# A graph network on one core: the row count of the edge scatters, the register reads of a matrix build, and where its weighted row sums are taken

## The chip, the cores and the metric

The kernel runs on one core of a Trainium2 chip. Its time is the device time of one execution in microseconds (us). Before the change it is 9042.87 us, the median of 3 runs (9040.23 to 9046.14).

## The reference

Four layers of a graph network run over N = 6250 nodes with D = 128 features and E = 100000 edges, each followed by a residual sum and a layer norm. The edges come sorted by `dst`; `edge_attr` has 64 numbers for each edge.

```python
def reference(x, src, dst, edge_attr_64, edge_weight, ...weights):
    x = _layernorm(x + mlp(relu(appnp(x, src, dst))))        # two hops over the edges
    x = _layernorm(x + hypergraph(x, node_idx=src, he_idx=dst))
    x = _layernorm(x + spmm(vals=edge_weight, rows=src, cols=dst))
    x = _layernorm(x + edge_attention(x, src, dst, edge_attr_64))
```

Two lines of the hypergraph layer matter here:

```python
        d_v = segment_sum(hyperedge_weight[he_idx], node_idx, num_segments=num_nodes)
        he_feat = segment_sum(x_prime[node_idx], he_idx, num_segments=num_he)
```

The kernel builds the matrix counts[node, hyperedge] (how many edges join the two) once, so that the second line and the one after it become matrix products, and the first one becomes a row sum of counts weighted with the hyperedges' weights. The attention layer takes a softmax over all edges and needs each edge's attributes beside the other edges of the same `src`.

## The kernel before

Edges lie on 128 partitions in NT = 784 columns. 100000 is not 128 x 784: partition 127 has only 432 of its columns filled. The kernel sorts the edges by `src` into NB = 49 buckets of 128 nodes, in a table `bucketed_edges` in HBM, with rows of 64 attributes, weight, dst, src and one spare number. Most layers then work from that table. A phase of the program (`phase`) is one block for all engines with its own semaphores, and a barrier for all engines closes it, so nothing of a phase runs beside the next one.

`bucket_starts` computes for each edge its row in the sorted table (`m.rank`, preset to zero at L690 and filled bucket by bucket by a predicated copy).

`bucket_edges` writes the table. It walks over the 784 columns in NI = 49 turns of U = 16. A turn has four quarters of four columns. For a quarter SP loads the attributes of its edges (L725) into `edge_rows`; ScalarE copies the row numbers into `idx` (as integers) and weight, dst and src into `edge_rows`; then POOL issues four indirect DMAs (L765), one for each column, which write the rows to the places that `idx` tells. SP and ScalarE may refill a quarter when its four scatters of the turn before have landed. Beside that VectorE and TensorE count, for each source node, the edges whose hyperedge lies past the last one. Since partition 127 ends in turn 27 (SPLIT = 27), both SP and POOL have two loops: one with 128 partitions for turns 0 to 26, and one with 127 for turns 27 to 48. POOL waits for the row numbers, the attributes and the three copies of a quarter before it issues the quarter's scatters; each engine issues its DMAs in the order in which they are written.

`build_counts` builds counts for one bucket of 128 nodes at a time, in NK = 5 pieces of KB = 512 hyperedges, so 49 x 5 = 245 lists of edge tiles. All the engines walk over buckets in the same order (`walk`). For each pair of tiles VectorE makes two one-hot matrices for each tile, source (128 columns, L1145) and destination (512 columns, L1147), in two buffers each, and TensorE multiplies them into the piece's PSUM bank (L1123). Where a list starts and how long it is is known only at run time: VectorE and TensorE each read three numbers into registers for each list (`tiles`, L1077 to L1081: first tile, pairs, pairs before it). TensorE opens and closes a bank with a matmul of zeros (L1117, L1124). ScalarE copies each closed bank into `rows[e]`, one of two buffers (L1103); SP stores the bucket (L1087). One bucket later VectorE multiplies the rows with the weights `hwrow` and sums each row, in one instruction (`late`, L1150 to L1154). The semaphore `emptied` counts the copied banks, `weighed` the row sums, `stored` the stores.

Of the kernel before, what the change touches and what calls it, by code (L numbers as in the profile page):

```python
# [13 lines left out]
P = 128  # L14
# [29 lines left out]
NK, KB = 5, 512  # L44
KW = NK * KB
SPLIT = (E - (P - 1) * NT) // U
CR = 3
UM = 12
GM = UM // G
# [29 lines left out]
def hold(eng, sem, value):  # L79

    eng.wait_ge(sem, value)
    eng.nop(nofuse=True)
# [579 lines left out]
def bucket_starts(nc, m):  # L662


    with phase(nc, "starts", "dve cnt_in_psum ends ends_in_psum ranked") as (S, block):
        @block.vector
        def _(v):
# [19 lines left out]
            v.wait_ge(S["ends_in_psum"], 2)  # L687
            step(V.tensor_copy(m.bstart[0:NB, :], m.ps[0:NB, 3, 0:1]))
            step(V.tensor_copy(m.endp[0:NB, :], m.ps[0:NB, 2, 0:1]))
            step(V.memset(m.rank[:, :], 0.0))  # L690
            mask = m.tabs[:, 0:NT]
            with v.Fori(0, NB) as i:
                b = bass.ds(i, 1)
# [17 lines left out]
def bucket_edges(nc, m, a):  # L711
# [5 lines left out]
    with phase(nc, "bucket", f"attr*{NQ} meta*{NQ} idx_ready scattered*{U} ready used_half weighed dve started") as (S, block):  # L717
# [37 lines left out]

        @block.gpsimd
        def _(pool):
            for first, end, n in ((0, SPLIT, P), (SPLIT, NI, P - 1)):
                with pool.Fori(first, end) as i:
                    for q in range(NQ):  # L760
                        hold(pool, S["idx_ready"], i * 2 + q // 2 + 1)
                        hold(pool, S["attr"][q], i * 16 + 16)
                        hold(pool, S["meta"][q], i * 3 + 3)
                        for k in range(QT * q, QT * q + QT):
                            nc.gpsimd.indirect_dma_start(a.bucketed, bass.IndirectOffsetOnAxis(m.idx[0:n, k:k + 1], 0),  # L765
                                                         m.erow[0:n, k, :], None).then_inc(S["scattered"][k], 16)

        @block.vector
        def _(v):
# [282 lines left out]
def build_counts(nc, m, a):  # L1052
# [6 lines left out]
    iotaI = m.hid[:, :, :].rearrange("p t d -> p (t d)").bitcast(I32)[:, 0:KB]  # L1059
    iotaK = m.junk[:, :, :].rearrange("p t d -> p (t d)").bitcast(FP16)[:, 0:KB]  # L1060
    zeros = m.zerob[:, 0:1].to_broadcast([P, KB])
    with phase(nc, "build", "iota dve ready used summed emptied stored*2 weighed degree root") as (S, block):

        def walk(eng, body, late=None):

            body(0, 0, 0)
            with eng.Fori(0, (NB - 1) // 2) as i:
                body(eng.snap(i * 2 + 1), 1, i)
                if late:
                    late(eng.snap(i * 2), 0)  # L1070
                body(eng.snap(i * 2 + 2), 0, i + 1)
                if late:
                    late(eng.snap(i * 2 + 1), 1)
            if late:
                late(NB - 1, 0)

        def tiles(eng, b, k):  # L1077

            at = b * (3 * NK) + 3 * k
            return [eng.value_load(m.startI[0:1, bass.ds(at + c, 1)], min_val=least, max_val=most)  # L1080
                    for c, least, most in ((0, 0, BT - 1), (1, 1, BT // 2 + 1), (2, 0, NK * (BT + NB)))]  # L1081

        @block.sync
        def _(sp):
# [8 lines left out]
        def _(pool):  # L1093
            nc.gpsimd.iota(iotaI, pattern=[[1, KB]], base=0, channel_multiplier=0).then_inc(S["iota"], 1)

        @block.scalar
        def _(act):
            def body(b, e, u):
                act.wait_ge(S["stored"][e], u * 16 + 16)
                act.wait_ge(S["weighed"], b + 1)  # L1100
                for k in range(NK):
                    act.wait_ge(S["summed"], b * NK + k + 1)
                    nc.scalar.copy(rows[e][:, k * KB:(k + 1) * KB], m.ps[:, k, :]).then_inc(S["emptied"], 1)  # L1103
            walk(act, body)
            act.wait_ge(S["degree"], 1)
            nc.scalar.activation(m.dv[:, :], m.dv[:, :], ACT.Sqrt).then_inc(S["root"], 1)

        @block.tensor
        def _(pe):
            T = nc.tensor  # L1110
            pe.sem_inc(S["used"], 2)
            pe.sem_inc(S["emptied"], NK)

            def body(b, e, u):
                for k in range(NK):
                    pe.wait_ge(S["emptied"], b * NK + k + 1)
                    T.matmul(m.ps[:, k, :], m.zerob[:, :], zeros, start=True, stop=False)  # L1117
                    lo, n, before = tiles(pe, b, k)
                    with pe.Fori(0, n) as j:
                        c = pe.snap((before + j) * 2)  # L1120
                        for h in range(2):
                            pe.wait_ge(S["ready"], c + (h + 1))
                            T.matmul(m.ps[:, k, :], ohs[h], ohd[h], start=False, stop=False).then_inc(S["used"], 1)  # L1123
                    T.matmul(m.ps[:, k, :], m.zerob[:, :], zeros, start=False, stop=True).then_inc(S["summed"], 1)  # L1124
            walk(pe, body)

        @block.vector
        def _(v):
            V, step = nc.vector, chain(v, S["dve"])
            v.sem_inc(S["weighed"], 2)  # L1130
            v.sem_inc(S["stored"][0], 16)
            v.sem_inc(S["stored"][1], 16)
            step(V.tensor_scalar(m.bF[:, :], m.iota[:, 0:NB], -float(P), None, ALU.mult))
            v.wait_ge(S["iota"], 1)
            step(V.tensor_copy(iotaK, iotaI))

            def body(b, e, u):
                for k in range(NK):
                    lo, n, before = tiles(v, b, k)
                    with v.Fori(0, n) as j:  # L1140
                        c = v.snap((before + j) * 2)
                        t = v.snap(nc.s_assert_within(lo + j * 2, 0, BT, skip_runtime_bounds_check_because="a list ends at the last tile"))
                        for h in range(2):
                            v.wait_ge(S["used"], c + (h + 1))
                            V.tensor_scalar(ohs[h], m.iotab[:, :], m.meta[:, bass.ds(t + h, 1), 2], m.bF[:, bass.ds(b, 1)],  # L1145
                                            ALU.subtract, ALU.is_equal)
                            V.tensor_scalar(ohd[h], iotaK, m.meta[:, bass.ds(t + h, 1), 1], -float(k * KB),  # L1147
                                            ALU.subtract, ALU.is_equal).then_inc(S["ready"], 1)

            def late(b, e):  # L1150
                v.wait_ge(S["emptied"], b * NK + 2 * NK)
                v.wait_ge(S["weighed"], b + 2)
                V.scalar_tensor_tensor(product, rows[e], 1.0, m.hwrow[:, :], ALU.mult, ALU.mult,
                                       accum_out=m.dv[:, bass.ds(b, 1)]).then_inc(S["weighed"], 1)  # L1154
            walk(v, body, late)
            v.wait_ge(S["weighed"], NB + 2)
            step(V.scalar_tensor_tensor(m.dv[:, :], m.chi[:, :], m.hwrow[:, M - 1:M], m.dv[:, :], ALU.mult, ALU.add))
            V.tensor_scalar(m.dv[:, :], m.dv[:, :], 1.0, None, ALU.max).then_inc(S["degree"], 1)
            v.wait_ge(S["root"], 1)
            step(V.reciprocal(m.dv[:, :], m.dv[:, :]))  # L1160
# [329 lines left out]
def gnn_kernel(nc, x, src, dst, attr, ew, w1, b1, w2, b2, hw, W, b, Wh, bh, Wn, bn, we, ft, ftb, out):  # L1490
    with ExitStack() as ctx, nc.allow_non_contiguous_dma(reason="2400 hyperedge weights"):
# [7 lines left out]
        a.table = nc.dram_tensor("node_table", (NP, D), FP32).ap()  # L1499
        a.table2 = nc.dram_tensor("node_table_xq", (NP, 2 * D), FP32).ap()  # L1500
        a.counts = nc.dram_tensor("edge_counts", (NP, KW), FP32).ap()
        a.bucketed = nc.dram_tensor("bucketed_edges", (BT * P, ROW), FP32).ap()
        m = Names()
        m.x, m.t = sb("x_nodes", [P, NB, D]), sb("t_nodes", [P, NB, D])
        m.agg, m.side = sb("agg", [P, AW]), sb("side_rows", [P, AW])
# [222 lines left out]
```

## Time and profile before

| stretch of the span (us) | what runs | length (us) | PE | DVE | ACT | POOL | granted clock |
|---|---|---|---|---|---|---|---|
| 0 to 594 | loading, degrees, row numbers | 594 | 152 | 445 | 5 | 8 | 1.00 |
| 594 to 1252 | bucketing, turns 0 to 26 | 658 | 225 | 168 | 52 | 425 | 1.00 |
| 1252 to 2272 | bucketing, turns 27 to 48 | 1020 | 128 | 143 | 37 | 901 | 1.00 |
| 2272 to 2410 | tile lists | 138 | 23 | 53 | 0 | 0 | 0.84 |
| 2410 to 3797 | matrix build | 1387 | 733 | 688 | 144 | 1 | 0.50 |
| 3797 to 9060 | the four layers | 5263 | 2941 | 2001 | 949 | 2697 | 0.68 |

The engines' columns are busy time in us. The profiled execution took 9061.97 us; its span, from the first to the last instruction, is 9060.2 us, at a mean granted clock of 0.735. No engine is busy throughout, and the stages have different limits, so each is to be read for itself. In rows of the trace PE is TensorE, DVE is VectorE, ACT is ScalarE, POOL is GpSimd and SP the engine that issues most loads and stores; a q behind the name (DVEq, SPq) means the engine's sequencer, which reads registers, branches and issues DMAs, and whose work is not in the busy time.

### The profile page before, as it was taken

How to read it: one execution, taken by the hardware profiler on the slowest of the kernel's cores; microseconds unless marked ns; L12 is line 12 of the kernel's file. 1: busy time of each engine (PE TensorE's matmuls, PEld its weight loads, DVE VectorE, ACT ScalarE, POOL GpSimd, SP SyncE). 2: the span in 40 equal slices, each digit the busy share in tenths (PEclk: the TensorE clock that was granted, in tenths of full speed). 3: DMA queues.
4: the chain of work that ended last, by engine and by line, in shares of the span. 5: the costliest groups of instructions: out<-in, count | busy, mean ns of one | idle time of the engine just before them, and what ended most of it. 6: DMA issues, size and time to landing. Idle time of an engine off the chain costs nothing. (4 is left out here: it accounts for less than half of the span.)

```text
span 9060.2 us, 106767 instructions
## 1 busy us (share of the span) xinstructions
PE 4201.5 (46%) x16675; PEld 2695.8 (30%) x16676; DVE 3497.8 (39%) x11583; ACT 1186.8 (13%) x4245; POOL 4031.6 (44%) x3613
## 2 busy tenths in 40 slices
PE   2413351000255555575876655543333335666665
PEld 1213351000011111143443333322223224665653
DVE  5862251000344454412123111133333354666666
ACT  0000000000011111000001000010000014444443
POOL 0026678888000000164650166646666625555551
PEclk9999999999755555587878755555555557888887
DMA  9201123333511111264644511111111113333332
GB/s 136 39 17 45 44 35 26 26 26 25 18 46 46 46 46 48 92 223 134 220 147 154 174 45 45 45 42 43 43 44 44 44 36 100 96 97 97 95 97 43
DMA packets 711539, 650.22 MB, mean 72 GB/s; under 512 B 535448, under 2 KB 604041, under 8 KB 692422
## 3 DMA queue, kind: packets, MB, share of 16 engines
q1 hardware_dynamic: 543542, 379.54, 15.7%
q0 software_dynamic: 167808, 268.93, 13.6%
q10 hardware_dynamic: 144, 1.28, 0.0%
q14 instruction: 32, 0.26, 0.0%
q8 instruction: 13, 0.21, 0.0%
HBM read 502.61 MB, written 144.17 MB: 71 GB/s over the span
## 5 line engine op out<-in xcount | busy, mean ns | idle before, releaser
L765 POOL DMA_INDIRECT bucketed_edges<-edge_rows,idx x784 | 1326.5, 1692 | 932.4 <-issue 846.7
L473 POOL DMA_INDIRECT gathered<-node_table,idx x576 | 544.3, 945 | 1725.9 <-ACT idx L464 1544.2
L1290 POOL DMA_INDIRECT gathered<-node_table_xq,idx x832 | 797.4, 958 | 744.4 <-issue 227.6
L354 POOL DMA_INDIRECT gathered<-node_table,idx x816 | 772.3, 946 | 501.7 <-ACT idx L345 251.9
L369 PE MATMUL ps<-onehots,gathered 128*128 128x128 f32 x1632 | 430.1, 443 | 853.6 <-DVE agg L397 643.1
L1123 PE MATMUL ps<-onehots 128*128 128x512 bf16 x862 | 523.8, 608 | 645.6 <-DVE onehots L1147 645.3
L611 POOL DMA_INDIRECT gathered<-node_table,idx x588 | 555.5, 945 | 332.0 <-issue 171.3
L423 PE MATMUL ps<-gathered,junk 128*128 128x512 f32 x1182 | 623.5, 636 | 127.9 <-DMA gathered<-edge_counts 127.6
L626 PE MATMUL ps<-onehots,gathered 128*128 128x128 f32 x1176 | 467.6, 501 | 409.5 <-DMA gathered<-node_table,idx 398.7
L369 PEld LDWEIGHTS ps<-onehots,gathered 128*128 128x128 f32 x1632 | 364.9, 327 | 918.7 <-issue 841.3
L796 PE MATMUL ps<-gathered 128*128 128x49 f32 x1568 | 353.0, 415 | 463.3 <-DVE gathered L783 312.8
L1145 DVE TENSOR_SCALAR onehots<-iota_b,side_rows,bF 128x128 bf16<-128x128 bf16 x862 | 270.7, 314 | 681.4 <-issue 619.1
L796 PEld LDWEIGHTS ps<-gathered 128*128 128x128 f32 x1568 | 340.4, 331 | 475.9 <-DVE gathered L783 323.0
L626 PEld LDWEIGHTS ps<-onehots,gathered 128*128 128x128 f32 x1176 | 294.7, 311 | 582.3 <-DMA gathered<-node_table,idx 563.9
L1123 PEld LDWEIGHTS ps<-onehots 128*128 128x128 bf16 x862 | 89.9, 104 | 1170.5 <-DVE onehots L1147 1170.5
L1379 PE MATMUL ps<-Wh,eT 128*128 128x128 f32 x1664 | 391.6, 321 | 58.5 <-issue 54.5
L384 DVE TENSOR_SCALAR onehots<-iota,off_t,ew_t 128x128 f32<-128x128 f32 x832 | 256.2, 365 | 405.2 <-issue 359.2
L1038 PE MATMUL ps<-tabs,ones 49*128 49x416 f32 x4 | 3.1, 937 | 865.9 <-DVE tabs L996 865.9
L524 DVE TENSOR_TENSOR onehots<-ps,off_t 128x512 f32<-128x512 f32 x152 | 104.3, 689 | 727.9 <-DMA bucketed_edges<-edge_rows,idx 425.0
L1380 PE MATMUL ps<-side_rows,ohT 128*128 x1664 | 374.3, 310 | 18.3 <-issue 17.7
L489 PEld LDWEIGHTS ps<-onehots,gathered 128*128 128x128 f32 x1152 | 235.9, 221 | 478.7 <-issue 459.7
L397 DVE TENSOR_TENSOR agg<-agg,ps 128x128 f32 x816 | 232.9, 285 | 361.0 <-issue 304.9
(368 smaller groups left out, 7581.2 us busy)
## 6 DMA issues: line engine op xcount, KB each, us to landing
gathered<-edge_counts SPq DMA_DIRECT2D x99, 1280.0 KB
edge_counts<-gathered SPq DMA_DIRECT2D x49, 1280.0 KB
gathered<-node_table,idx POOLq DMA_INDIRECT x1980
bucketed_edges<-edge_rows SPq DMA_DIRECT2D x52, 544.0 KB
edge_rows<-bucketed_edges SPq DMA_DIRECT2D x208, 128.0 KB
gathered<-edge_counts SPq DMA_DIRECT2D x48, 512.0 KB
side_rows<-edge_counts SPq DMA_DIRECT2D x48, 512.0 KB
edge_rows<-in_edge_attr_dram SPq DMA_DIRECT2D x108, 128.0 KB
```

The source lines that it names most:

```text
L354: nc.gpsimd.indirect_dma_start(g[:, k, :], None, table, bass.IndirectOffsetOnAxis(m.idx[:, k:k + 1], 0)).then_inc(S["landed"][k], 16)
L369: last = nc.tensor.matmul(m.ps[:, q, e * P:(e + 1) * P], g[:, k, :], m.oh[:, k, :], start=True, stop=True)
L423: mm = nc.tensor.matmul(m.ps[:, k, :], m.junk[:, j, :], row_piece(m, j, k), start=first, stop=False)
L473: nc.gpsimd.indirect_dma_start(g[:, k, :], None, a.table, bass.IndirectOffsetOnAxis(m.idx[:, k:k + 1], 0)).then_inc(S["landed"][k], 16)
L611: nc.gpsimd.indirect_dma_start(g[:, k, :], None, a.table, bass.IndirectOffsetOnAxis(m.idx[:, k:k + 1], 0)).then_inc(S["landed"][k], 16)
L626: last = nc.tensor.matmul(m.ps[:, q, 0:P], g[:, k, :], m.oh[:, k, :], start=e == 0, stop=e == G - 1)
L765: nc.gpsimd.indirect_dma_start(a.bucketed, bass.IndirectOffsetOnAxis(m.idx[0:n, k:k + 1], 0), m.erow[0:n, k, :], None).then_inc(S["scatter ...
L796: last = nc.tensor.matmul(m.ps[:, 7, 0:NB], lo[:, h * HALF + k, :], hi[:, h * HALF + k, :], start=False, stop=False)
L1123: T.matmul(m.ps[:, k, :], ohs[h], ohd[h], start=False, stop=False).then_inc(S["used"], 1)
L1290: nc.gpsimd.indirect_dma_start(g[:, k, :], None, a.table2, bass.IndirectOffsetOnAxis(m.idx[:, k:k + 1], 0)).then_inc(S["landed"][s], 16)
L1379: T.matmul(out, m.eT[:, 2 * h + e // 2, :], m.Wh[:, e % 2, :], start=True, stop=False)
L1380: last = T.matmul(out, m.ohT[:, G * h + e, :], m.side[:, bass.ds(start[e], P)], start=False, stop=True)
```

## The change

There are three edits.

Scatters: POOL has one loop for all 49 turns, and each scatter takes 128 rows. For the empty places of partition 127 (columns 432 to 783) `m.rank` is preset to DUMP + column, a row behind the table's end; the table is 784 rows longer. SP's loads still have two loops.

Register reads: VectorE and TensorE read the 15 numbers of a bucket with one instruction (`lists`) in place of three reads for each of five lists; only the check of a list's third number (`bounded`) is done when the list starts. The matmul that closes a bank has one column in place of 512.

Row sums: VectorE's `late` is gone. POOL multiplies the bucket's rows with the weights when its five banks are copied, and ScalarE, after the copies of the next bucket, sums the product. A new semaphore, `multiplied`, counts the products; ScalarE's copies wait for it where they waited for `weighed`, which ScalarE's sums now raise.

```diff
@@ bucket_starts
-            step(V.memset(m.rank[:, :], 0.0))
+            step(V.tensor_scalar(m.rank[:, :], m.tF[:, 0:NT], float(DUMP), None, ALU.add))
@@ bucket_edges, POOL
-            for first, end, n in ((0, SPLIT, P), (SPLIT, NI, P - 1)):
-                with pool.Fori(first, end) as i:
+            with pool.Fori(0, NI) as i:
+                for q in range(NQ):
...
-                            nc.gpsimd.indirect_dma_start(a.bucketed, bass.IndirectOffsetOnAxis(m.idx[0:n, k:k + 1], 0),
-                                                         m.erow[0:n, k, :], None).then_inc(S["scattered"][k], 16)
+                        nc.gpsimd.indirect_dma_start(a.bucketed, bass.IndirectOffsetOnAxis(m.idx[:, k:k + 1], 0),
+                                                     m.erow[:, k, :], None).then_inc(S["scattered"][k], 16)
@@ build_counts
-        def tiles(eng, b, k):
-
-            at = b * (3 * NK) + 3 * k
-            return [eng.value_load(m.startI[0:1, bass.ds(at + c, 1)], min_val=least, max_val=most)
-                    for c, least, most in ((0, 0, BT - 1), (1, 1, BT // 2 + 1), (2, 0, NK * (BT + NB)))]
+        def lists(eng, engine, b):
+
+            got = nc.values_load_multi_w_load_instructions(m.startI[0:1, bass.ds(b * (3 * NK), 3 * NK)], engines=[engine])[1]
+            return [got[3 * k:3 * k + 3] for k in range(NK)]
+
+        def bounded(eng, before):
+
+            return eng.snap(nc.s_assert_within(before, 0, NK * (BT + NB)))
@@ POOL
             nc.gpsimd.iota(iotaI, pattern=[[1, KB]], base=0, channel_multiplier=0).then_inc(S["iota"], 1)
+            def body(b, e, u):
+                hold(pool, S["emptied"], b * NK + 2 * NK)
+                hold(pool, S["weighed"], b + 2)
+                nc.gpsimd.tensor_tensor(product, rows[e], m.hwrow[:, :], ALU.mult).then_inc(S["multiplied"], 1)
+            walk(pool, body)
@@ ScalarE
                 act.wait_ge(S["stored"][e], u * 16 + 16)
-                act.wait_ge(S["weighed"], b + 1)
+                act.wait_ge(S["multiplied"], b + 1)
...
+                if not isinstance(b, int):
+                    add(b - 1)
+            def add(b):
+                act.wait_ge(S["multiplied"], b + 3)
+                nc.scalar.activation(product, product, ACT.Identity, accum_out=m.dv[:, bass.ds(b, 1)]).then_inc(S["weighed"], 1)
             walk(act, body)
+            add(NB - 1)
@@ TensorE, and VectorE in the same way
+                at = lists(pe, mybir.EngineType.PE, b)
                 for k in range(NK):
...
-                    lo, n, before = tiles(pe, b, k)
+                    n, before = at[k][1], bounded(pe, at[k][2])
...
-                    T.matmul(m.ps[:, k, :], m.zerob[:, :], zeros, start=False, stop=True).then_inc(S["summed"], 1)
+                    T.matmul(m.ps[:, k, 0:1], m.zerob[:, :], m.zerob[:, 0:1], start=False, stop=True).then_inc(S["summed"], 1)
@@ VectorE
-            def late(b, e):
-                v.wait_ge(S["emptied"], b * NK + 2 * NK)
-                v.wait_ge(S["weighed"], b + 2)
-                V.scalar_tensor_tensor(product, rows[e], 1.0, m.hwrow[:, :], ALU.mult, ALU.mult,
-                                       accum_out=m.dv[:, bass.ds(b, 1)]).then_inc(S["weighed"], 1)
-            walk(v, body, late)
+            walk(v, body)
```

On VectorE this is the way from a list's last one-hot to the next list's first one before (`onehots` is the pair of one-hot buffers, `start_i` the numbers read, ISA a wait or a register operation):

```order
L1147 TENSOR_SCALAR onehots<-junk,side_rows 128x512
L1140 REGISTER_ALU
L1140 COMPARE_AND_BRANCH
L1080 TENSOR_LOAD start_i
L1080 ISA x2
L1080 TENSOR_LOAD start_i
L1080 ISA x2
L1080 TENSOR_LOAD start_i
L1080 ISA x2
L1140 UNCONDITIONAL_BRANCH
L1140 ISA
L1145 ISA
```

And the same way after:

```order
L1160 TENSOR_SCALAR onehots<-junk,side_rows 128x512
L1153 REGISTER_ALU
L1153 COMPARE_AND_BRANCH
L1078 ISA x2
L1153 UNCONDITIONAL_BRANCH
L1153 ISA
L1158 ISA
L1158 TENSOR_SCALAR onehots<-iota_b,side_rows,bF 128x128
```

Three reads with their checks have left the way between two lists, and the check of one number has stayed.

On POOL this is the matrix build before (the fill of a row of numbers, L1094, between two barriers):

```order
L73 UNCONDITIONAL_BRANCH
L75 ISA x2
L1092 UNCONDITIONAL_BRANCH
L1094 IOTA hid 128x512
L73 UNCONDITIONAL_BRANCH
L75 ISA
```

And after (`gathered` holds both the bucket's rows and the product, `side_rows` the weights):

```order
L1091 IOTA hid 128x512
L1096 TENSOR_TENSOR gathered<-gathered,side_rows 128x2560
L1067 UNCONDITIONAL_BRANCH
L1067 ISA
L82 ISA
L1096 TENSOR_TENSOR gathered<-gathered,side_rows 128x2560
L82 ISA x2
L1096 TENSOR_TENSOR gathered<-gathered,side_rows 128x2560
L1067 REGISTER_ALU
L1067 COMPARE_AND_BRANCH
```

POOL, which had nothing to do while the buckets were built, now has one instruction over 2560 columns for each bucket.

On SP this is the loop of the edge loads for turns 27 to 48, before and after alike but for a line number (quoted from before):

```order
L725 DMA edge_rows<-in_edge_attr_dram 127x4x64
L81 REGISTER_ALU x4
L725 ISA
L725 DMA edge_rows<-in_edge_attr_dram 127x4x64
L81 REGISTER_ALU x4
L725 ISA
L725 DMA edge_rows<-in_edge_attr_dram 127x4x64
L81 REGISTER_ALU x4
L725 ISA
L725 DMA edge_rows<-in_edge_attr_dram 127x4x64
```

SP's loads stay as they are, with 127 partitions, while POOL's scatters of the same turns take 128.

## Rows read from the trace of the kernel before

**Rows 1.** Windows, L765 on POOL: stretch, us, POOL busy (count), clock, DMA share, GB/s

```profile
594.70:1251.70 657.00, 425.13 (x432) 1.00 0.16 44
1251.70:1306.70 55.00, 42.80 (x16) 1.00 0.32 24
1306.70:2267.40 960.70, 858.59 (x336) 1.00 0.39 26
```

**Rows 2.** Timeline of POOL: start, us, engine, line, operation, [idle before, releaser]

```profile
810.84 1.13 POOL L765 DMA_INDIRECT bucketed_edges<-edge_rows,idx  x1 [7.24 <-DMA edge_rows<-in_edge_attr_dram]
...
817.61 0.96 POOL L765 DMA_INDIRECT bucketed_edges<-edge_rows,idx  x1 [0.30 <-issue]
...
1826.61 2.54 POOL L765 DMA_INDIRECT bucketed_edges<-edge_rows,idx  x1 [0.30 <-issue]
```

**Rows 3.** Groups by line, 2410 to 3797: busy, mean ns | idle before, releaser

```profile
L1123 PE MATMUL ps<-onehots 128*128 128x512 bf16 x862 | 523.8, 608 | 645.6 <-DVE onehots L1147 645.3
L1153 DVE SCALAR_TENSOR_TENSOR gathered<-gathered,side_rows 128x2560 f32<-128x2560 f32 x49 | 138.4, 2825 | 8.4 <-issue 8.3
```

**Rows 4.** The one-hots in that view; then all engines' windows: PE, PEld, DVE, ACT, POOL

```profile
L1147 DVE TENSOR_SCALAR onehots<-junk,side_rows 128x512 bf16<-128x512 f16 x862 | 304.1, 353 | 7.3 <-issue 0.4
L1145 DVE TENSOR_SCALAR onehots<-iota_b,side_rows,bF 128x128 bf16<-128x128 bf16 x862 | 270.7, 314 | 681.4 <-issue 619.1
...
2410.00:3797.00 1387.00, 733.08 (x1352) 151.11 (x1352) 687.54 (x1828) 143.97 (x246) 0.56 (x1) 0.50 0.11 46
```

**Rows 5.** Timeline of DVE around two list starts, the second with the row sum

```profile
2901.72 0.35 DVE L1147 TENSOR_SCALAR onehots<-junk,side_rows 128x512 bf16<-128x512 f16 x1
2904.74 0.32 DVE L1145 TENSOR_SCALAR onehots<-iota_b,side_rows,bF 128x128 bf16<-128x128 bf16 x1 [2.67 <-issue]
...
2905.82 0.35 DVE L1147 TENSOR_SCALAR onehots<-junk,side_rows 128x512 bf16<-128x512 f16 x1
2906.58 0.31 DVE L1145 TENSOR_SCALAR onehots<-iota_b,side_rows,bF 128x128 bf16<-128x128 bf16 x1 [0.41 <-issue]
...
2915.95 0.35 DVE L1147 TENSOR_SCALAR onehots<-junk,side_rows 128x512 bf16<-128x512 f16 x1
...
2919.39 0.32 DVE L1145 TENSOR_SCALAR onehots<-iota_b,side_rows,bF 128x128 bf16<-128x128 bf16 x1
```

**Rows 6.** DMA queues, 808.5 to 809.5: queue, packets, MB, share of 16 engines

```profile
q1 hardware_dynamic: 528, 0.13, 57.9%
...
edge_rows<-in_edge_attr_dram SPq DMA_DIRECT2D x1, 128.0 KB
```

**Rows 7.** The same view, 1244 to 1249, and its second row 1268.8 to 1285.3

```profile
q1 hardware_dynamic: 339, 0.09, 7.6%
...
q1 hardware_dynamic: 1016, 0.26, 7.9%
```

**Rows 8.** Timeline of SP's issues of loads: start, us that SP was held

```profile
1256.74 9.90 SPq L725 DMA_DIRECT2D edge_rows<-in_edge_attr_dram  x1
...
1267.30 7.72 SPq L725 DMA_DIRECT2D edge_rows<-in_edge_attr_dram  x1
...
1275.97 8.54 SPq L725 DMA_DIRECT2D edge_rows<-in_edge_attr_dram  x1
```

**Rows 9.** Register reads in the build and in a later stage: count, ns min/median/max

```profile
L1080 DVEq TENSOR_LOAD <-start_i x735: 297/304/554, 2411.7 to 3785.9; - x184
...
L98 DVEq TENSOR_LOAD <-start_i x37: 3/1099/1108, 6418.0 to 7283.1; - x37
```

**Rows 10.** The start of the span on POOL and DVE: start, us

```profile
3.03 5.44 POOL L178 MEMSET agg<- 128x6400 f32 x1
...
4.70 3.85 DVE L196 CAST iota<-iota_i 128x128 f32<-128x128 int32 x1
...
8.58 0.23 DVE L197 CAST iota_b<-iota_i 128x128 bf16<-128x128 int32 x1
```

**Rows 11.** A wide activation of ScalarE in later stages: count, ns min/median/max

```profile
L959 ACT ACTIVATE gathered<-x_nodes x8: 2762/2816/2870, 4841.5 to 9031.0; 128x3072 f32<-128x3072 f32 x4, 128x3200 f32<-128x3200 f32 x4
```

More of the change, by code:

```diff
@@ L46 @@
 SPLIT = (E - (P - 1) * NT) // U
+DUMP = BT * P
 CR = 3
@@ L757, in _ @@
         def _(pool):
-            for first, end, n in ((0, SPLIT, P), (SPLIT, NI, P - 1)):
-                with pool.Fori(first, end) as i:
[L760 to L764, printed above, removed]
-                            nc.gpsimd.indirect_dma_start(a.bucketed, bass.IndirectOffsetOnAxis(m.idx[0:n, k:k + 1], 0),
-                                                         m.erow[0:n, k, :], None).then_inc(S["scattered"][k], 16)
+            with pool.Fori(0, NI) as i:
+                for q in range(NQ):
+                    hold(pool, S["idx_ready"], i * 2 + q // 2 + 1)
+                    hold(pool, S["attr"][q], i * 16 + 16)
+                    hold(pool, S["meta"][q], i * 3 + 3)
+                    for k in range(QT * q, QT * q + QT):
+                        nc.gpsimd.indirect_dma_start(a.bucketed, bass.IndirectOffsetOnAxis(m.idx[:, k:k + 1], 0),
+                                                     m.erow[:, k, :], None).then_inc(S["scattered"][k], 16)
         @block.vector
@@ L1061, in build_counts, with walk @@
     zeros = m.zerob[:, 0:1].to_broadcast([P, KB])
-    with phase(nc, "build", "iota dve ready used summed emptied stored*2 weighed degree root") as (S, block):
-        def walk(eng, body, late=None):
+    with phase(nc, "build", "iota dve ready used summed emptied stored*2 multiplied weighed degree root") as (S, block):
+        def walk(eng, body):
             body(0, 0, 0)
@@ L1068, in walk @@
                 body(eng.snap(i * 2 + 1), 1, i)
-                if late:
-                    late(eng.snap(i * 2), 0)
                 body(eng.snap(i * 2 + 2), 0, i + 1)
[L1072 to L1075, printed above, removed]
-        def tiles(eng, b, k):
-            at = b * (3 * NK) + 3 * k
-            return [eng.value_load(m.startI[0:1, bass.ds(at + c, 1)], min_val=least, max_val=most)
-                    for c, least, most in ((0, 0, BT - 1), (1, 1, BT // 2 + 1), (2, 0, NK * (BT + NB)))]
+        def lists(eng, engine, b):
[3 more added lines that the diff above has]
+            return eng.snap(nc.s_assert_within(before, 0, NK * (BT + NB)))
         @block.sync
@@ L1130, in _ @@
             v.sem_inc(S["weighed"], 2)
+            v.sem_inc(S["multiplied"], 2)
             v.sem_inc(S["stored"][0], 16)
@@ L1137, in body @@
             def body(b, e, u):
+                at = lists(v, mybir.EngineType.DVE, b)
                 for k in range(NK):
-                    lo, n, before = tiles(v, b, k)
+                    lo, n, before = at[k][0], at[k][1], bounded(v, at[k][2])
                     with v.Fori(0, n) as j:
@@ L1501, in gnn_kernel @@
         a.counts = nc.dram_tensor("edge_counts", (NP, KW), FP32).ap()
-        a.bucketed = nc.dram_tensor("bucketed_edges", (BT * P, ROW), FP32).ap()
+        a.bucketed = nc.dram_tensor("bucketed_edges", (DUMP + NT, ROW), FP32).ap()
         m = Names()
```

## The prediction

> **What bounds the kernel now.** I read the busy time by stage first. Two stages are touched: the bucketing, which ends at 2267 us of the span, and the matrix build from 2410 to 3797 us. The change must be priced inside each, since a barrier closes both.
>
> In the bucketing the last scatter ends the stage, and POOL issues all 784. The table of POOL by stretch [rows 1] divides it: turns 0 to 26 (128-row scatters) take 657.0 us for 432 scatters, 24.3 us a turn; turn 27 takes 55.0; turns 28 to 48 take 960.7 us for 336 scatters, 45.7 us a turn. The single rows [rows 2] give the reason: a 128-row scatter holds POOL 0.96 us with 0.30 us to the next, a 127-row one 2.54 us with 0.30. Sixteen of the short ones make 20.2 us, of the long ones 45.4 us, which is the whole turn. So POOL's issue bounds the second part. In the first part it is not alone: 0.96 us scatters leave 4 us a turn in waits such as the 7.24 us for the load of `edge_rows` [rows 2].
>
> In the build, VectorE sets the pace: TensorE spent 645.6 us idle before its one-hot matmuls, all but 0.3 us of it for L1147 of VectorE [rows 3]. VectorE itself is mostly not computing (575 us of one-hots in a stage of 1387 [rows 3, 4]); its sequencer is reading registers. From the last one-hot of a list to the first of the next 3.02 us pass, where from pair to pair inside a list it is 0.76 us (2905.82 to 2906.58) [rows 5].
>
> **The change, part 1: 128-row scatters.** POOL's cost of turns 27 to 48 falls from 45.4 us to 20.2 us each. That would save 22 x 25.2 = 554 us if nothing else were late. Something is. SP still loads the edge rows of turns 27 to 48 with 127 partitions, and such a load is slow: a 128-partition load of 512 packets passes in 1 us on 57.9% of 16 engines, some nine at once [rows 6], while a 127-partition load shows 339 packets in 5 us on 7.6% of 16, which is 1.2 engines [rows 7]. Its 508 packets need 508 / 339 x 5 = 7.5 us, 128-row scatters beside it included. Two of them back to back, 1016 packets, filled 16.5 us, 8.25 us each, with long scatters beside them [rows 7]. They queue on one engine: SP is held 9.90, 7.72 and 8.54 us in issuing three in a row [rows 8]. A turn has four of them, so 30 to 33 us of that one engine. Today this hides under POOL's 45.4 us; with POOL at 20.2 us it is what is late next. A quarter's own loop (load 8 us, four scatters 5.1 us, landing and issue a few us) is under 20 us, so four quarters keep the engine full, and the load is the bound.
>
> I take 8.0 us a load, 32.0 us a turn: between the two rows, as the short scatters stand beside it in the first of them, and a queued load also pays a hand-over. The fourth load of turn 27, issued at 1267.30 [rows 8], should be in at about 1283; 21 turns follow, then four scatters of 1.26 us: 1283 + 672 + 5 = 1960 instead of 2267.4, **308 us saved**. With 7.5 to 7.6 us it is 341, with the mean of SP's three blocked issues (8.72 us) 247. The default of the rank table (one VectorE instruction for another) and 352 spare rows written cost nothing visible.
>
> **Part 2: one register read per bucket.** Three reads lie in each of 245 list starts (735 [rows 9]); 3.02 - 0.76 us makes 2.26 us for the three with what checks them, of which the reading instruction itself is 0.304 us [rows 9]. One check of a register pair stays per list, about 0.3 us (a third of a read's 0.75 us, by the order of instructions). A crossing thus falls from 3.02 to about 1.06 us: 244 x 1.96 = 478 us. Against it stands one read of 15 words per bucket: reads of 16 words took 1.10 us [rows 9], with its address work 1.3 us, 49 x 1.3 = 64 us. TensorE makes the same trade on its own side, and its waits were for VectorE [rows 3], so I let it stay hidden; the shorter closing matmul helps it. Net **414 us saved**.
>
> **Part 3: row sums on POOL and ScalarE.** VectorE loses a 2.83 us instruction per bucket [rows 3], but that lay under its own register reads: the crossing with it is 3.44 us (2915.95 to 2919.39) against 3.02 without [rows 5]. Worth 48 x 0.42 = **20 us**. ScalarE's added sum of 2560 columns costs about 2.4 us (a 3072 to 3200 column activation took 2.82 [rows 10]); ScalarE is idle most of the stage, the five PSUM banks give it a bucket's time, and nothing waits.
>
> POOL's product is the dangerous edit. The trace has no POOL product, but it has a long POOL instruction beside VectorE: a fill of 6400 columns from 3.03 to 8.47 us. VectorE's 128-column cast started at 4.70 and ended at 8.55, 3.85 us, when a cast of that size took 0.23 us just after [rows 11]. That cast was held until POOL was done. VectorE's one-hots are instructions of the cast's kind (one tensor in, one out, all in SBUF, 512 columns in 353 ns [rows 4], 1.5 columns a ns), and POOL's product starts some 2.7 us into the next bucket's one-hots, after ScalarE's last copy and its sum. So I count the product's whole time as lost on VectorE, 48 times. Its price is bounded by the fill: 0.85 ns a column, 2.2 us for 2560 columns if one stream counts, 6.5 us if two reads and a write count singly. I take 5.4 us (two and a half streams, as reads and writes overlap in part): 48 x 5.4 = **259 us lost** (106 to 312). At the end of the stage product and sums run in the open, some 6 us more than now. Build: 414 + 20 - 259 - 6 = **169 us saved**.
>
> The Trainium skill's page "SBUF — State Buffer", section "SBUF: two separate sides", speaks against this edit: VectorE and GpSimd share a pair of ports, an exclusive lock, which a VectorE instruction in a two-port mode and a GpSimd instruction each take for their whole time. The cast's row agrees, in one case and for a fill; whether a product does the same no row shows. The page "GPSIMD Engine Reference", section "Performance versus the Vector engine", measures 4497 ns for a product-like sum of 2048 columns; scaled, 5.6 us here, an estimate from that page; by it the loss would be 269 us and the sum 467 us instead of 477.
>
> **The sum.** 308 + 169 = 477 us. The profiled execution took 9061.97 us (span 9060.2); the median of the runs shown is 9042.87, 19.1 us less. I subtract from the median: **8566 us**.
>
> **Rivals.**
> *VectorE is not held.* A product reads, a fill does not, and the one-hots may not be of the cast's kind. Then part 3 costs nothing but the tail: 308 + 428 = 736 us, 8307 us. For it: only one row shows holding, and two-input VectorE instructions are not tested. Against: that row is clean, a factor of 17 in the cast's time.
> *The loads do not bind.* If turns ran like turns 0 to 26, 24.3 us, the first part would save 1015.7 - 22 x 24.3 = 481 us, and with 169 the time is 8393 us. Against it: 508 packets on one engine cannot overlap with the next 508.
> *The first part gains less.* In turns 0 to 26 POOL waited up to 7.24 us for a load that moves in 1 us, at about every second turn, so something besides the load delays SP. If that adds to the one-engine loads, 22 x 3.6 = 79 us are given back: 8645 us. If POOL's product also waits for VectorE's pauses and holds it at the upper 6.5 us, 53 us more: 8698 us.
> *Slower than before.* The mechanism is again the product: it would have to hold VectorE for more than (308 + 428) / 48 = 15.3 us a bucket, over twice its upper bound, by being held itself between one-hots while VectorE waits for sums two buckets behind. Decided at 15.3 us; at 16.5 us the kernel takes about 9100 us.
> *The change doesn't do what it says.* Were the scatters still 2.54 us with 128 rows, only 169 us would remain, 8874 us; turns 0 to 26 issue just that form at 0.96 us.
>
> **How the numbers follow.** Forecast (loads bind, VectorE held) 0.68; not held 0.15; loads don't bind 0.05; less gained 0.08; scatters unchanged 0.01; slower 0.03. The forecast's own bounds are 341 + 322 and 247 + 116 us, 8380 to 8680 us. With the second case (8274 to 8368) and the third covered and most of the fourth, the range is 8270 to 8720 us. A measurement of this kernel tells about 0.2% (18 us) from no change: faster 0.96, same 0.01, slower 0.03.
>
> **What would show it.** Right: scatters of 0.96 us throughout; turns of about 32 us from turn 27, with POOL waiting for loads of `edge_rows`; the last scatter near 1950 us; list crossings near 1.1 us; one gap of 5 to 6 us in VectorE's one-hots per bucket, covering POOL's product, or single one-hots as long as that; a build of about 1215 us. Wrong: turns of 20 to 25 us (loads spread or hidden), one-hots still 0.31 and 0.35 us while the product runs, or a new wait of TensorE for anything but one-hots.

## The result, and the profile after

| | before | after |
|---|---|---|
| median of 8 runs (us) | 9044.50 (9023.23 to 9051.28) | 8587.52 (8568.55 to 8603.39) |
| profiled execution, span (us) | 9060.2 | 8580.9 |
| first to last scatter (us) | 1672.7 | 1347.4 |
| matrix build, barrier to barrier (us) | 1385 | 1245 |
| all behind the build (us) | 5263 | 5247 |

The ratio is 0.9498, with an interval of 0.9486 to 0.9509: 457 us faster, where 477 were forecast. Between the two profiled executions 325 us went from the bucketing, 140 from the build, and the rest, 14 us, from stages that the change leaves alone.

**The bucketing.** The windows of L765 on POOL answer to [rows 1] (stretch, us, busy and count, clock, DMA share, GB/s):

```profile
595.10:1247.10 652.00, 429.27 (x433) 1.00 0.17 44
1247.10:1268.00 20.90, 9.98 (x11) 1.00 0.11 30
1268.00:1943.00 675.00, 335.13 (x342) 1.00 0.13 34
```

The last stretch still holds six scatters of turn 27; turns 28 to 48 by themselves run from 1279.7 us and last 663 us in place of 960.7. POOL is busy for half of the stretch. What it waits for stands in the timeline of POOL over one turn (start, us, operation, idle before and what ended it):

```profile
1501.77 0.96 POOL L765 DMA_INDIRECT bucketed_edges<-edge_rows,idx  x1 [3.08 <-DMA edge_rows<-in_edge_attr_dram]
1503.04 0.97 POOL L765 DMA_INDIRECT bucketed_edges<-edge_rows,idx  x1 [0.30 <-issue]
...
1510.05 0.97 POOL L765 DMA_INDIRECT bucketed_edges<-edge_rows,idx  x1 [3.49 <-DMA edge_rows<-in_edge_attr_dram]
...
1518.35 0.98 POOL L765 DMA_INDIRECT bucketed_edges<-edge_rows,idx  x1 [3.50 <-DMA edge_rows<-in_edge_attr_dram]
```

Each quarter waits some 3 us for its load. The DMA queues over that turn, 1500 to 1531.7, answer to [rows 7]:

```profile
q1 hardware_dynamic: 2034, 0.52, 7.8%
...
edge_rows<-in_edge_attr_dram SPq DMA_DIRECT2D x5, 127.0 KB
```

2034 packets are four loads of 508, and 7.8% of 16 engines is 1.2: what one engine does that works without a pause for the whole turn of 31.7 us, 7.9 us a load.

**The build.** The windows of all engines, and the groups by line, answer to [rows 3] and [rows 4]:

```profile
2089.00:3334.00 1245.00, 637.07 (x1352) 149.97 (x1352) 681.02 (x1729) 257.94 (x344) 273.51 (x50) 1.00 0.12 52
```

```profile
L1134 PE MATMUL ps<-onehots 128*128 128x512 bf16 x862 | 518.4, 608 | 364.5 <-DVE onehots L1160 363.4
L1158 DVE TENSOR_SCALAR onehots<-iota_b,side_rows,bF 128x128 bf16<-128x128 bf16 x862 | 413.8, 480 | 549.7 <-issue 353.6 <-PE ps L1134 155.6
L1160 DVE TENSOR_SCALAR onehots<-junk,side_rows 128x512 bf16<-128x512 f16 x862 | 303.0, 352 | 1.5
L1096 POOL TENSOR_TENSOR gathered<-gathered,side_rows 128x2560 f32<-128x2560 f32 x49 | 273.0, 5572 | 967.5 <-ACT gathered L1112 947.1 <-ACT gathered L1106 20.4
L1128 PE MATMUL ps<-zero_b 128*128 128x512 bf16 x245 | 145.0, 592 | 237.3 <-issue 219.2 <-ACT gathered L1106 18.1
...
L1112 ACT ACTIVATE gathered<-gathered 128x2560 f32<-128x2560 f32 x49 | 114.6, 2339 | 5.7 <-POOL gathered L1096 5.7
```

VectorE's one-hots are still what TensorE's one-hot matmuls (L1134) wait for. The matmul that opens a bank (L1128) has a new wait of 219 us in all, since TensorE now reads a bucket's numbers ahead of it; TensorE's read ends at about the same time as VectorE's. VectorE's source one-hots (L1158) take 143 us more than the 270.7 of before, though they are the same 862 instructions. The timeline of two bucket starts shows why, and shows something else too:

```profile
2691.08 0.35 DVE L1160 TENSOR_SCALAR onehots<-junk,side_rows 128x512 bf16<-128x512 f16 x1
...
2692.99 0.34 SPq L1084 DMA_DIRECT2D edge_counts<-gathered  x1
...
2693.85 0.31 DVE L1158 TENSOR_SCALAR onehots<-iota_b,side_rows,bF 128x128 bf16<-128x128 bf16 x1 [2.41 <-issue]
...
2695.22 5.57 POOL L1096 TENSOR_TENSOR gathered<-gathered,side_rows 128x2560 f32<-128x2560 f32 x1 [20.64 <-ACT gathered L1112]
...
2695.69 5.16 DVE L1158 TENSOR_SCALAR onehots<-iota_b,side_rows,bF 128x128 bf16<-128x128 bf16 x1 [0.42 <-issue]
2700.77 0.34 DVE L1160 TENSOR_SCALAR onehots<-junk,side_rows 128x512 bf16<-128x512 f16 x1
...
2715.48 0.35 DVE L1160 TENSOR_SCALAR onehots<-junk,side_rows 128x512 bf16<-128x512 f16 x1
...
2717.39 0.33 SPq L1084 DMA_DIRECT2D edge_counts<-gathered  x1
...
2719.62 5.57 POOL L1096 TENSOR_TENSOR gathered<-gathered,side_rows 128x2560 f32<-128x2560 f32 x1 [18.83 <-ACT gathered L1112]
2722.52 2.73 DVE L1158 TENSOR_SCALAR onehots<-iota_b,side_rows,bF 128x128 bf16<-128x128 bf16 x1 [6.68 <-issue]
2725.17 0.34 DVE L1160 TENSOR_SCALAR onehots<-junk,side_rows 128x512 bf16<-128x512 f16 x1
```

At the first start 2.77 us pass from the old bucket's last one-hot to the new one's first; then the product stops a one-hot of 0.31 us for 5.16. At the second start 7.04 us pass, and the product, which began meanwhile, holds for only some 2.4 us. Of the 48 starts 12 are of the first kind and 36 of the second. The source view of the register read (ns, min/median/max) tells what the 7 us are:

```profile
L1073 PEldq TENSOR_LOAD <-start_i x49: 1579/5645/5709, 2089.3 to 3300.8; - x49
L1073 DVEq TENSOR_LOAD <-start_i x49: 1560/5542/5646, 2090.0 to 3300.3; - x49
```

One read of 15 words takes 1.57 us in buckets 4, 8, 12, ... (1.8 us in the first bucket), and in the 36 between 5.44 to 5.65 us on VectorE and 5.59 to 5.71 us on TensorE. Bucket b's numbers begin at word 15 x b, so the short reads are those whose start is divisible by four words. In each long one SP's store of the finished bucket was issued while it ran.

### The profile page after: what moved, and what is told of

It reads as the page before. It is cut to its first block and busy times, and to the rows that moved or that the text cites. A ratio compares the mean times of both kernels' runs of the same rounds, so it can differ in the third digit from the quotient of the medians.

```text
span 8580.9 us, 102334 instructions
## 1 busy us (share of the span) xinstructions
PE 4099.3 (48%) x16675; PEld 2695.4 (31%) x16676; DVE 3447.8 (40%) x11485; ACT 1299.3 (15%) x4343; POOL 3751.0 (44%) x3662
## 5 line engine op out<-in xcount | busy, mean ns | idle before, releaser
L765 POOL DMA_INDIRECT bucketed_edges<-edge_rows,idx x784 | 774.4, 988 | 1159.6 <-issue 804.1
L1096 POOL TENSOR_TENSOR gathered<-gathered,side_rows 128x2560 f32<-128x2560 f32 x49 | 273.0, 5572 | 967.5 <-ACT gathered L1112 947.1
L1134 PE MATMUL ps<-onehots 128*128 128x512 bf16 x862 | 518.4, 608 | 364.5 <-DVE onehots L1160 363.4
L1158 DVE TENSOR_SCALAR onehots<-iota_b,side_rows,bF 128x128 bf16<-128x128 bf16 x862 | 413.8, 480 | 549.7 <-issue 353.6
L643 DVE TENSOR_TENSOR onehots<-ps,off_members 128x512 f32<-128x512 f32 x150 | 103.1, 688 | 647.8 <-DMA gathered<-node_table,idx 332.6
```

## Experiments

Here "the one-hots" is the time from the first to the last one-hot of the build; "held" is by how much the busy time of the two kinds of one-hots exceeds the 270.7 + 304.1 us of before.

| kernel | ratio to before | one-hots (us) | read, median (us) | held (us) |
|---|---|---|---|---|
| before | 1 | 1373.9 | three of 0.30 a list | 0 |
| after | 0.9498 (0.9486 to 0.9509) | 1227.6 | 5.54 | 142 |
| after again | 0.9500 (0.9481 to 0.9519) | 1227.7 | 5.55 | 143 |
| scatters alone | 0.9656 (0.9636 to 0.9676) | 1373.9 | three of 0.30 a list | 0 |
| sums on VectorE | 0.9424 (0.9405 to 0.9443) | 1109.5 | 5.46 | 0 |
| steps of 16 words | 0.9485 (0.9464 to 0.9506) | 1185.2 | 1.56 | 242 |
| store late | 0.9515 (0.9497 to 0.9533) | 1227.7 | 3.40 | 221 |
| product twice | 0.9785 (0.9763 to 0.9806) | 1468.3 | 5.55 | 393 |
| loads split | 0.9306 (0.9280 to 0.9332) | 1227.7 | 5.56 | 143 |
| split loads, 16 words, sums on VectorE | 0.9021 (0.9003 to 0.9039) | 970.0 | 1.56 | 0 |

The runs fell on several chips, on which before took from 9044 to 9094 us; so they are compared by their ratios.

**The scatters alone** (the build of before with the rest of the change):

```diff
-    with phase(nc, "build", "iota dve ready used summed emptied stored*2 multiplied weighed degree root") as (S, block):
+    with phase(nc, "build", "iota dve ready used summed emptied stored*2 weighed degree root") as (S, block):
...
-        def lists(eng, engine, b):
+        def tiles(eng, b, k):
...
```

> The changed kernel with the matrix build of before: the scatters alone. Theory: the bucketing's gain stands by itself, 2267.4 - 1942.5 = 325 us by the two traces, turns 27 to 48 of 31.7 us, and the build keeps its 1383 us: about 8718 us, ratio 0.964. Rival: part of the build's gain is TensorE's clock (granted 0.50 in the build before, 1.00 after), which the shorter bucketing gives back; then this build too shows 1.00 and is shorter by 20 us or more, below 8700 us.

8784.67 us beside 9090.19, ratio 0.9656: 0.0344 of it, some 311 us on the first chip, where 325 were expected. The window of its build:

```profile
2104.00:3489.00 1385.00, 715.90 (x1316) 150.90 (x1352) 688.03 (x1827) 143.81 (x246) 0.29 (x1) 1.00 0.11 46
```

The granted clock is 1.00 (2.4 GHz) here, where [rows 4] has 0.50 (1.2 GHz), and the stage lasts the same 1385 us. The rival is out: the rise of the granted clock is not where the build's gain comes from. That a faster TensorE would give the build nothing does not follow. The matmuls that close one bank and open the next, 512 columns each, start 0.43 us apart in before and in this run alike (the first two pairs of lines), while the same matmuls of zeros in a layer of before, where 1.00 is granted too, start every 0.217 us (the last line, five in a row):

```profile
2902.53 0.63 PE L1124 MATMUL ps<-zero_b 128*128 128x512 bf16 x1
2902.96 0.63 PE L1117 MATMUL ps<-zero_b 128*128 128x512 bf16 x1
...
2902.11 0.63 PE L1124 MATMUL ps<-zero_b 128*128 128x512 bf16 x1
2902.54 0.63 PE L1117 MATMUL ps<-zero_b 128*128 128x512 bf16 x1
...
4188.24 1.25 PE L431 MATMUL ps<-zero_b 128*128 128x512 bf16 x5
```

So TensorE ran no faster in this build, whatever the row of the clock says; no run shows the build at the quicker pace.

**Sums on VectorE** (POOL's product and ScalarE's sum undone):

```diff
-            walk(pool, body)
...
-                    add(b - 1)
...
-            walk(v, body)
+            walk(v, body, late)
```

> The changed kernel with the row sums back on VectorE, as before, and none on POOL and ScalarE. Theory (POOL's product holds VectorE's one-hots: 2.6 us in 36 buckets whose register read is long, 4.85 us in the 12 others, by the trace of after): the hold goes, 152 us, and the row sum of 2.83 us lies under the register read, at a cost of some 10 us: about 8440 us, ratio 0.933, no one-hot over 0.4 us. Rival (the held one-hots cost nothing, TensorE being late anyway): 8587 us or up to 100 us more, as VectorE gets 49 x 2.83 us of work back.

The hold is gone: no one-hot is longer than 0.32 us.

```profile
L1150 DVE TENSOR_SCALAR onehots<-iota_b,side_rows,bF x862: 309/315/318, 2102.5 to 3211.7; 128x128 bf16<-128x128 bf16 x173
```

The build's one-hots shrink by 118 us, of 142 expected: the hold gave back 135, and the row sum made the bucket starts 17 us longer, most of it lying under the long reads. The time fell by less, 0.0074 or some 67 us. The remainder is in the edge attention, some 40 to 60 us longer in this trace than in the three that shared its chip. The edit does not touch that stage, and why it was longer was not found out. Beside the scatters alone this run has only the register reads and the shorter closing matmul more: together they take 264 us off the one-hots (1373.9 to 1109.5). The two were not tried apart.

**Steps of 16 words** (each bucket's numbers start at a multiple of 16 words):

```diff
-            got = nc.values_load_multi_w_load_instructions(m.startI[0:1, bass.ds(b * (3 * NK), 3 * NK)], engines=[engine])[1]
+            got = nc.values_load_multi_w_load_instructions(m.startI[0:1, bass.ds(b * 16, 3 * NK)], engines=[engine])[1]
...
+            step(V.tensor_copy(m.startI[0:1, 0:16 * NB].rearrange("p (b c) -> p b c", c=16)[:, :, 0:3 * NK],
+                               rowF.rearrange("p (b c) -> p b c", c=3 * NK)))
```

> The changed kernel with a bucket's 15 numbers at every 16th word of the table, so that each read starts at a multiple of 16 words. In after the read of buckets 0, 4, 8, ... (start divisible by 4 words) takes 1.57 us, the 36 others 5.45 to 5.65. Theory (the start's alignment decides): all reads 1.57 us; per long read about 2 us come back (the rest goes to a longer hold by POOL's product): 36 x 2 = 72, about 8515 us. Rival (the read's time against the store of the bucket decides, by 0.05 us between 1.57 and the store's issue at 1.62 us): the reads with the store's issue at 1.20 us stay at 5.5, 24 of 48, and the time stays within 40 us of 8587.

```profile
L1076 DVEq TENSOR_LOAD <-start_i x49: 1551/1559/1802, 2106.1 to 3274.0; - x49
...
L1163 DVE TENSOR_SCALAR onehots<-junk,side_rows 128x512 bf16<-128x512 f16 x862 | 424.9, 493 | 1.7
L1161 DVE TENSOR_SCALAR onehots<-iota_b,side_rows,bF 128x128 bf16<-128x128 bf16 x862 | 391.6, 454 | 405.9 <-issue 210.9 <-PE ps L1137 154.4
```

All reads fall to 1.56 us, also in the starts where SP issues the store 1.14 us into the read: the alignment theory holds. An aligned read ends before the store's first packet, which comes 2.0 us or more after the read's start, so no read at such a start stood beside a moving store here. The gain is another matter: 36 x 4 us left the reads, and the product, now in the midst of one-hots, took 100 us of it back (held 242 in place of 142). The build gains 42 us; in the time it cannot be told from nothing.

**Store late** (SP's store of a bucket waits for POOL's product of it):

```diff
-                hold(sp, S["emptied"], b * NK + 2 * NK)
+                hold(sp, S["multiplied"], b + 3)
```

> The changed kernel with SP's store of a bucket issued only when POOL's product of that bucket is done, some 6 us later than now. Theory (the store's packets stretch a read that is still running when they start; after ends its long reads 0.3 to 0.6 us behind the store's last packet): no read over 2.5 us, and some 60 to 75 us saved, about 8520 us. Rival (a read from an unaligned start costs 5.5 us by itself): reads as in after, time within 20 us of 8587.

```profile
L1073 DVEq TENSOR_LOAD <-start_i x49: 1560/3395/3429, 2100.7 to 3311.0; - x49
```

Neither theory alone: an unaligned read takes 3.40 us with no store beside it, 1.84 more than an aligned one, and the store adds another 2.1. Each theory had one of the two causes. And the 2.1 us a bucket brought nothing, since the hold rose from 142 to 221 us.

**Loads split** (112 and 15 partitions in place of 127 in turns 27 to 48), beside after again:

```diff
-                sp.dma_start(m.erow[0:n, t0:t0 + QT, 0:DE], rows[0:n, bass.ds(i * U + t0, QT), :]).then_inc(S["attr"][q], 16)
+                lo = n if n == P else 112
+                sp.dma_start(m.erow[0:lo, t0:t0 + QT, 0:DE], rows[0:lo, bass.ds(i * U + t0, QT), :]).then_inc(S["attr"][q], 16)
+                if lo < n:
+                    sp.dma_start(m.erow[lo:n, t0:t0 + QT, 0:DE], rows[lo:n, bass.ds(i * U + t0, QT), :]).then_inc(S["more"][q], 16)
```

> The changed kernel itself, beside the next runs on the same chip: ratio 0.950 to before, last scatter some 1347 us behind the first, turns 27 to 48 of 31.7 us, 36 of 49 register reads of 5.5 us. All theories expect the same; it is the base for the differences.

8589.43 us, ratio 0.9500, last scatter 1344 us behind the first.

> The changed kernel with the loads of turns 27 to 48 split into 112 and 15 partitions, two DMAs with a semaphore each, the same rows loaded. Theory (the 127-partition load runs through one DMA engine and its four in a turn are the turn's 31.7 us): the load spreads over the engines, turns 27 to 48 fall to the 24.3 us of turns 0 to 26 or, if what slows those is the histogram beside them, to 20 to 24 us after it ends; 22 x 7.4 = 163 to 230 us saved, ratio 0.925 to 0.932. Rival (SP's issue, or ScalarE's meta copies, bound the turn): 31 us turns, ratio 0.950, or slower by the second issue.

8427.07 us, 162 us less than after on the same chip. The windows of POOL's scatters in it, turns 0 to 26 and 27 to 48, and of its build:

```profile
594.10:1244.00 649.90, 422.35 (x425) 1.00 0.17 44
1244.00:1793.50 549.50, 354.81 (x360) 1.00 0.16 43
...
1940.00:3185.00 1245.00, 636.96 (x1352) 149.93 (x1352) 681.33 (x1729) 257.94 (x344) 273.22 (x50) 0.50 0.12 52
```

Turns 27 to 48, from 1254.4 us, fall to 24.5 us: the load of 127 partitions was the bound. The Trainium skill's page "DMA: Bandwidth & Descriptors", section "Why a DMA increments its semaphore by 16 and not by 1", has the rule: a DMA spreads over the largest number up to 16 that divides its slowest dimension, so 127 partitions go to one engine and 112 to 16; the loads agree (1.2 engines before, 24.5 in place of 31.7 us a turn once split). When the histogram ended at 1525 us the turns fell only from 25.2 to 23.8 us, so it is not the main thing that keeps them above the 20.2 us of POOL's own issue. The build's granted clock is 0.50 here and 1.00 in after, and both last 1245 us.

**All three** (split loads, 16-word steps, sums on VectorE):

> The changed kernel with the split loads, the 15 numbers at every 16th word, and the row sums on VectorE as before. Theory: 163 us or more from the loads; in the build, from the 1109 us between the first and the last one-hot that the sums on VectorE gave, 36 reads shorter by 3.9 us, of which the row sum of 2.83 us takes a part back (a list start with the row sum was 3.44 us before, so 6.6 to 3.4 us): 36 x 3.2 = 115 us, build 995 us. In all 8587 - 163 - 118 - 115 = 8190 us, ratio 0.906. Rival (the parts share one bound, TensorE or the store): the build stays above 1050 us, ratio 0.915 or more.

8164.37 us (8148.68 to 8175.15), ratio 0.9021, 425 us under after on the same chip. Its build, 982 us where 995 were expected:

```profile
1941.00:2923.00 982.00, 642.40 (x1352) 149.90 (x1352) 683.79 (x1827) 143.82 (x246) 0.55 (x1) 0.50 0.16 65
```

Undone alone, the sums on POOL gave back 118 us of the one-hots and the unaligned reads 42; undone together they give back 258, 98 more than the sum. Each had hidden under the other.

**Two inputs** (the one-hots as instructions with two tensor inputs):

```diff
-                            V.tensor_scalar(ohs[h], m.iotab[:, :], m.meta[:, bass.ds(t + h, 1), 2], m.bF[:, bass.ds(b, 1)],
-                                            ALU.subtract, ALU.is_equal)
+                            V.scalar_tensor_tensor(ohs[h], m.iotab[:, :], m.meta[:, bass.ds(t + h, 1), 2],
+                                                   m.bF[:, bass.ds(b, 1)].to_broadcast([P, P]), ALU.subtract, ALU.is_equal)
```

> The changed kernel with VectorE's one-hots made by an instruction with two input tensors (the second a column spread over the row) in place of one. Theory (POOL's product holds VectorE only in the one-input form on 16-bit data that gets 1.5 columns a ns): the one-hots become slower, 512 columns at about 1 column a ns or 0.55 us, but none is held while the product runs: longest one-hot under 1 us; the time is then 8587 - 150 + 862 x 0.25 to 0.35, some 8650 to 8740 us. Rival (POOL's product holds every instruction of VectorE): one one-hot per bucket of 3 to 5 us remains, and the time is over 8800 us.

```profile
L1159 DVE SCALAR_TENSOR_TENSOR onehots<-iota_b,side_rows,bF x862: 334/351/5555, 2094.1 to 3421.0; 128x128 bf16<-128x128 bf16 x173
...
L1161 DVE SCALAR_TENSOR_TENSOR onehots<-junk,side_rows,lists x862: 734/746/754, 2094.3 to 3421.3; 128x512 bf16<-128x512 f16 x173
```

8677.7 us in one run lies where the theory put it (8650 to 8740), and the theory is wrong: 48 one-hots are held, up to 5.56 us. The time fits by luck. Half the pace and a second input do not save them. The Trainium skill's page "SBUF — State Buffer", section "SBUF: two separate sides", says that a VectorE instruction with two SBUF inputs also shuts out, and is shut out by, a GpSimd instruction that reads SBUF; this run agrees. Whether one with a single input at the slow pace would pass was not tried.

**Product twice** (POOL makes each product two times):

```diff
+                nc.gpsimd.tensor_tensor(product, rows[e], m.hwrow[:, :], ALU.mult).then_inc(S["first"], 1)
+                hold(pool, S["first"], b + 1)
```

> The changed kernel with POOL's product of each bucket made twice, one after the other, so that 5.57 us more of it stand beside VectorE's one-hots. Theory (VectorE stands still for the whole of a product that meets its one-hots): 48 x 5.3 to 5.6 = 254 to 269 us more, some 8850 us, ratio 0.978 to 0.981; held one-hots twice as many, the second of a pair near 5.2 us. Rival (a hold happens once, as the lock's change of hands, or costs little since TensorE has work in store): less than 60 us more, ratio under 0.957.

```profile
L1160 DVE TENSOR_SCALAR onehots<-iota_b,side_rows,bF 128x128 bf16<-128x128 bf16 x862 | 665.8, 772 | 543.3 <-issue 353.3 <-PE ps L1136 155.9
```

Ratio 0.9785: 0.0285 more than after again, some 258 us, within the 254 to 269 expected; the one-hots last 241 us longer, and 96 are held in place of 48. The second product of a pair meets only one-hots, and holds one for up to 5.56 us: such a product costs close to its whole time.

**One semaphore a quarter**, on top of all three:

```diff
-                        for k in range(QT * q, QT * q + QT):
-                            hold(sp, S["scattered"][k], i * 16)
+                        hold(sp, S["scattered"][q], i * (16 * QT))
```

> The kernel with split loads, 16-word steps and sums on VectorE, and one semaphore for the four scatters of a quarter in place of four, so that SP and ScalarE wait once per quarter instead of four times. Theory (what keeps turns at 24.3 us instead of POOL's 20.2 is SP's sequencer, whose steps take 0.70 us each in stretches of the bucketing: fewer steps, shorter wait): turns of 20.3 to 22 us in both halves, 49 x 2.5 to 4 = 120 to 195 us saved on 8164, ratio 0.881 to 0.889. Rival (the time between a load's issue and its data, or the landing of the scatters, sets the wait): turns stay at 24 us or more, ratio 0.90.

8230.07 us beside 9093.99, ratio 0.9053 (0.9033 to 0.9072): no gain over 0.9021. POOL's waits for loads fell from 173.4 to 0.6 us, yet turns only from 24.1 and 24.9 to 22.9 and 23.5 us (first and second part), and the windows of all engines behind the last scatter show where even that went:

```profile
1730.00:1806.00 76.00, 73.45 (x344) 73.13 (x343) 56.78 (x211) 0.00 (x0) 0.00 (x0) 1.00 0.00 0
```

For 76 us TensorE and VectorE finish the histogram, which had ended at 1546 us in the kernel before this edit, 247 us ahead of the last scatter. So the stage ends with another piece of work than before. Why the histogram ran later, and the rest of the waits on POOL, stay open.

## Why the prediction was right, and where it missed

**Scatters and loads: right.** The 784 scatters take 0.96 to 1.51 us, with a median of 0.97 and none left at 2.54, and the load of 127 partitions became the bound: 7.9 us a load and 31.7 us a turn, where 8.0 and 32.0 were taken; 325 us in place of 308. That the loads bind is shown by splitting them (162 us).

**List starts: right.** Inside a bucket a list now starts 1.02 us after the last, where 1.06 was worked out.

**The read per bucket: the step that failed.** It was sized at 1.3 us from 16-word reads in a later stage [rows 9], so that a bucket start would take 2.36 us. Twelve take 2.76 and 36 take 7.0: 285 us in place of 113. Two causes were not thought of, the start's alignment (1.56 or 3.40 us) and the store beside it (2.1 us more), and even a read from an aligned start took 1.56 us where the 16-word reads had taken 1.10. TensorE's new wait for its own read, which the prediction had named as a sign of being wrong, is part of the same miss.

**The product: the mechanism right, its cost mis-sized.** It takes 5.57 us, where 5.4 was estimated from the fill [rows 10], and holds VectorE as forecast. The Trainium skill's page "GPSIMD Engine Reference", section "Performance versus the Vector engine", has 4497 ns for a sum of 2048 columns, from which the prediction estimated 5.6 us; the trace agrees. (The prediction names the fill as [rows 11] and ScalarE's activation as [rows 10]; in the list they stand the other way round.) But 259 us were charged and 142 paid, as 36 of 48 products began while VectorE was waiting for its register read. With aligned reads it was 242. So a miss of 172 us on one side met one of 117 on the other. The tail is 5.9 us longer, as forecast (6); the list starts gave some 20 us more than the working had (769 us before and 200 us inside the buckets after, where it had 757 and 208). The build came out at 140 in place of 169. The total is near the forecast by that cancelling, which is luck, as much as by the working.

**Rivals.** "VectorE is not held" is refuted by the sums on VectorE and by the doubled product. "The loads do not bind" is refuted by splitting them. "The first part gains less" did not come: the stalls of turns 0 to 26 do not add to the one-engine loads, and turns of 24 to 25 us come back when the loads are spread. "Slower" would have needed 15.3 us a bucket; no one-hot of after was held longer than 5.17 us. "The change doesn't do what it says" is out by the scatters of 0.97 us.

## What to carry to other kernels

Moving the row sum from VectorE to POOL freed nothing here: before such a move, price POOL's instruction at its whole time on VectorE's path wherever VectorE has work to do beside it, as the doubled product shows. When two new waits may fall on the same time, cost them together, and undo them together too, since undoing either alone here gave 118 and 42 us and both gave 258. When a slow step is sped up, look at once at what it had hidden, here loads of 127 partitions that moved at the pace of one DMA engine until they were split into 112 and 15.

## What the runs showed of the hardware that was not expected

- On VectorE's sequencer a register read of 15 words from SBUF took 1.56 us where it began at a multiple of four words, 3.40 us elsewhere, and 5.44 to 5.65 us elsewhere with a 1280 KB store of the same core beside it. On TensorE's it took 1.58, 3.57 and 5.59 to 5.71 us.
- The build's length was the same at a granted clock of 0.50 and of 1.00 (1385 us in before and with the scatters alone; 1245 us in after and with the loads split), and two matmuls of 512 columns back to back started 0.43 us apart in before and with the scatters alone, where a layer granted 1.00 shows 0.217 us. So a granted clock of 1.00 did not tell TensorE's pace in the build.
- VectorE instructions with two inputs, at 0.746 us for 512 columns, were held by POOL's product like those of 0.353 us.
